# Loads, linear sum and barrier of a masked-difference and quantised feed-forward kernel in another order

**Trace summary.** One profiled execution on the slowest core, in us unless ns is written; L12 is line 12 of the kernel. 1 busy time (PEld: TensorE's weight loads), 2 busy tenths in 40 slices (PEclk: granted clock), 3 DMA queues, 4 the chain that ended last, 5 costly groups with the idle time before them and its releaser, 6 DMA issues.

```text
span 474.2 us, 5886 instructions
## 1 busy us (share of the span) xinstructions
PE 453.2 (96%) x2080; PEld 318.0 (67%) x2088; DVE 310.0 (65%) x449; ACT 311.9 (66%) x384; POOL 2.8 (1%) x12
## 2 busy tenths in 40 slices
PE   6978999999999999999999999999999989999996
PEld 2446686868686868677777777777777868444442
DVE  1477666667575757584848475757575755778885
ACT  1578767676767676767676768585858474355662
POOL 2000000000000000000000000000000000000000
PEclk9979999999999999999999999999999999999999
DMA  8999999999999999999999999999999991983334
GB/s 308 360 413 417 423 415 422 414 423 413 420 415 407 416 414 418 388 420 377 420 395 420 366 417 411 416 396 424 380 424 363 336 364 51 347 362 135 161 148 179
DMA packets 32266, 173.06 MB, mean 365 GB/s; under 512 B 6242, under 2 KB 6370, under 8 KB 15842
## 3 DMA queue, kind: packets, MB, share of 16 engines
q1 hardware_dynamic: 27474, 156.27, 81.6%
q10 hardware_dynamic: 4752, 16.32, 8.9%
HBM read 156.85 MB, written 15.73 MB: 364 GB/s over the span
## 4 chain that ended last, share of the span: by engine, by line
PE 84%; DVE 6%; DMA 4%; SPq 2%; ACT 2%; issue 1%; DVEq 0%
PE dif L375 21%; PE lin L392 13%; PE lin L393 12%; PE lin L394 12%; PE dif L488 5%; PE ab L316 5%; DMA w_raw<-in_w2t 4%; DVE h2t L796 4%; PE ab L358 3%; PE ab L351 3%; PE lin L488 3%; PE ab L488 3%; PE dif L307 1%; ACT ring L538 1%; PE dif L480 1%
## 5 line engine op out<-in xcount | busy, mean ns | idle before, releaser
L538 ACT ACTIVATE ring<-ring_i 128x1024 fp32r<-128x1024 int32 x160 | 162.9, 1052 | 39.2 <-DMA ring_i<-in_mask 38.0
L375 PE MATMUL dif<-ring,xs 128*128 128x512 f32 x512 | 174.5, 423 | 5.5 <-ACT ring L538 2.4
L375 PEld LDWEIGHTS dif<-ring,xs 128*128 128x128 f32 x512 | 90.3, 191 | 31.6 <-ACT ring L538 8.5
L392 PE MATMUL lin<-w_hi,xw 128*128 128x512 f32 x256 | 102.1, 399 | 2.5 <-DVE h2t L796 2.5
L393 PE MATMUL lin<-w_lo,xw 128*128 128x512 f32 x256 | 100.6, 393 | 0.0
L394 PE MATMUL lin<-w_hi,xs 128*128 128x512 f32 x256 | 100.0, 391 | 0.0
L782 DVE TENSOR_SCALAR ring<-ring_i 128x1024 fp32r<-128x1024 int32 x96 | 64.3, 684 | 6.4 <-DMA ring_i<-in_mask 6.0
L392 PEld LDWEIGHTS lin<-w_hi,xw 128*128 128x128 f32 x256 | 48.2, 188 | 18.8 <-DVE h2t L796 8.6
L394 PEld LDWEIGHTS lin<-w_hi,xs 128*128 128x128 f32 x256 | 48.2, 188 | 10.9
L393 PEld LDWEIGHTS lin<-w_lo,xw 128*128 128x128 f32 x256 | 48.2, 188 | 10.5
L789 DVE SCALAR_TENSOR_TENSOR h2t<-dif,coef,h2t 64x1024 f32<-64x1024 f32 x31 | 39.7, 1279 | 2.6 <-ACT h2t L544 1.9
(11 more groups left out here) (105 smaller groups left out, 435.5 us busy)
## 6 DMA issues: line engine op xcount, KB each, us to landing
ring_i<-in_mask SPq DMA_DIRECT2D x128, 1024.0 KB, 12.2
x<-in_x ACTq DMA_DIRECT2D x15, 512.0 KB, 7.9
back<-x_scratch SPq DMA_DIRECT2D x14, 512.0 KB, 10.9
out<-back SPq DMA_DIRECT2D x14, 512.0 KB, 2.6
x_scratch<-x ACTq DMA_DIRECT2D x13, 512.0 KB, 7.6
w_raw<-in_w2t SPq DMA_DIRECT2D x8, 512.0 KB, 15.3
w_words<-in_wqt SPq DMA_DIRECT2D x2, 512.0 KB, 7.8
cond<-in_cond_w SPq DMA_DIRECT2D x32, 16.0 KB, 10.8
```

The costliest lines, as they stand in the source:

```text
L375: mm = pe.matmul(dif[par][:, i, :], lhs, ring[:, t % R, i * HALF:(i + 1) * HALF], start=(c == 0), stop=(c == KC - 1))
L392: pe.matmul(lin[:, i, :], xw[:, k, :], w_hi[:, k, cols], start=(k == 0), stop=False)
L538: nc.scalar.activation(ring[:, t % R, :], ring_i[:, t % R, :], ACT.Copy, scale=2.0, bias=-1.0)\
```

**Old kernel.**

- median of 3 runs: 477.74 us (476.5 to 479.29)
- profiled execution: 476.04 us, span 474.2 us
- PE busy: 453.2 us (96%)
- DVE / ACT busy: 310.0 us (65%) / 311.9 us (66%)
- POOL busy: 2.8 us
- DMA: 173.06 MB, mean 365 GB/s

**Task.**

```python
# x: 32 x 64 x 1024; each sample picks one of 16 conditioning matrices
y = einsum('bct,bcd->bdt', x, W_cond[token])
x = x + autocorrelation_mix(y)              # top lags of the autocorrelation, softmax over them
h = x @ W.T + b                             # linear, f32
h = h + coeff[:, None, None] * einsum('bsi,bio->bso', x, 2 * mask - 1)   # mask: 32 x 1024 x 1024 int32
scale = abs(h).max() / 127                  # one maximum over all of h
out = round(h / scale).int8 @ w_int.T       # integer product
x = x + out.bfloat16 * (scale * w_scale).bfloat16 + bias
```

**Change tried.**

- Loads: the conditioning matrices of pair 0 come ahead of the first mask; masks alternate with the parts of W; the last two parts of W and the bias row follow inside pair 0. Three small loads go from SyncE to ScalarE's queue.
- The head: `w_hi` is cast by GpSimd, not by ScalarE; `w_lo` is made later; the first sum x1 is released in two halves.
- `LEAD` is 3, not 2.
- The linear halves go through bank 0 and bank 1 of `lin` in another order, so that bank 0 is complete three halves ahead of bank 1, and each bank is added to h by itself.
- The last pair: its linear part goes to a bank of `ab` and a bank of `lin`, starts at step 1, and is added to h at steps 11 and 12 and transposed at step 13, without the last sample's difference. That difference, once it is there, is copied from PSUM, transposed and scaled by a product with `both_rows` (two identity blocks times the coefficient), and added to the transposed h. Fewer `keep_warm` products stand there.
- Integer weights of the feed-forward part: three on VectorE and five on ScalarE, in place of five and three.

The diff, cut:

```diff
-LEAD = 2
+LEAD = 3
+HALVES = ((0, 0), (1, 0), (0, 1), (1, 1), (2, 0), (2, 1), (3, 0), (3, 1),
+          (4, 0), (4, 1), (5, 0), (6, 0), (7, 0), (5, 1), (6, 1), (7, 1))
+LOW_DONE = HALVES.index((7, 0))
 DVE_STEPS = (1, 3, 4, 12, 13, 15)
+DVE_FIRST = (1, 13, 15)
+SIGNS_AHEAD = 4
...
+def linear_halves(p, s):
+    if p == LAST - 1 and s >= 5:
+        return [(p, h) for h in ((0, 1), (2,), (3, 4), (5,), (6, 7), (8,), (9, 10), (11,), (12, 13), (14,), (15,))[s - 5]]
+    if s >= 5:
+        return [(p, s - 5)]
+    if s < 4 and p > 0:
+        return [(p - 1, h) for h in ((11,), (12,), (13,), (14, 15))[s]]
+    return []
+LAST_HALVES = {1: (0,), 2: (1,), 3: (2, 3), 4: (4,), 5: (5, 6), 6: (7,), 7: (8, 9), 8: (10,), 9: (11, 12), 10: (13,),
+               11: (14, 15)}
...
-            load_mask(0)
             sp.wait_ge(tok_in, 16)
             sp.wait_ge(pool_const, 2)
-            for pair in range(2):
-                load_cond(pair, 0)
-                load_cond(pair, 1)
+            load_cond(0, 0)
+            load_cond(0, 1)
+            load_mask(0)
+            load_cond(1, 0)
+            load_cond(1, 1)
             load_mask(1)
             load_w(0)
             load_mask(2)
...
             load_w(1)
+            load_mask(3)
             load_w(2)
-            load_mask(3)
+            load_mask(4)
             load_w(3)
...
+            load_mask(5)
             load_w(4)
-            load_mask(4)
             load_w(5)
-            load_w(6)
-            load_mask(5)
-            load_w(7)
...
+                    if p == 0 and s == 1:
+                        sp.dma_start(bias_row[:], bias.rearrange("(a n) -> a n", a=1).broadcast_to([P, L]))\
+                            .then_inc(bias_in, 16)
+                    if p == 0 and s == 3:
+                        load_w(6)
+                        load_w(7)
...
             def linear(p, h):
-                k, i = h // 2, h % 2
-                if h == 0:
-                    wait(pe, h2_sb, p)
+                k, i = HALVES[h]
+                if k == 0:
+                    wait(pe, h2_sb, 2 * p - 1 + i)
...
+                    if s == 13 and p == LAST:
+                        pe.wait_ge(before_last_sb, 2)
+                        pe.wait_ge(ht_sb, 2 * LAST)
+                        for half in range(2):
+                            for c in range(4):
+                                mm = pe.transpose(quarters(half)[:, c, :], h2t[:, LAST, 4 * half + c, :], eye[:])
+                            mm.then_inc(ht_mm, 1)
...
-            keep_warm(12, dif[0][:, 0, :], table)
-            pe.wait_ge(ht_sb, 2 * LAST)
-            for half in range(2):
-                pe.wait_ge(last_h2_sb, half + 1)
-                for c in range(4):
-                    k = 4 * half + c
-                    mm = pe.transpose(quarters(half)[:, c, :], h2t[:, LAST, k, :], eye[:])
-                mm.then_inc(ht_mm, 1)
-            keep_warm(32, dif[0][:, 0, :], table)
+            keep_warm(2, dif[0][:, 0, :], table)
+            pe.wait_ge(rows_sb, 2)
+            for half, there in enumerate([last_dif0_sb, last_dif1_sb]):
+                pe.wait_ge(there, 1)
+                for k in range(4 * half, 4 * half + 4):
+                    mm = pe.matmul(lin[:, half, (k % 4) * C:(k % 4 + 1) * C], last_dif[:, k * P:(k + 1) * P],
+                                   both_rows[:], start=True, stop=True)
+                mm.then_inc(last_t, 1)
+            keep_warm(20, dif[0][:, 0, :], table)
...
             act.wait_ge(sign_used, CHUNKS)
-            act.wait_ge(ht_mm, 2 * LAST)
-            for i in range(2):
-                nc.scalar.activation(h2_of(LAST)[C:P, i * HALF:(i + 1) * HALF], dif[1][0:C, i, :], ACT.Copy,
-                                     scale=coef[0:C, B - 1:B]).then_inc(last_part_sb, 1)
+            nc.scalar.activation(last_dif[:, 0:HALF], dif[1][:, 0, :], ACT.Copy).then_inc(last_dif0_sb, 1)
+            integer_weights(6)
+            integer_weights(7)
...
                 for s in range(STEPS):
-                    if p == 0 and s == 5:
+                    if p == 0 and s == 13:
                         add_bias(0)
-                    if s == 0 and o >= 0:
+                    if s == 0 and 0 <= o < LAST - 1:
                         both_parts(2 * p - 1)
-                    if s == (0 if p == LAST else 4) and o >= 0:
-                        add_linear(o)
-                    convert(STEPS * p + s + LEAD)
-                    if p == 0 and s in (2, 3, 4, 6, 8):
-                        weights_low({2: 3, 3: 4, 4: 5, 6: 6, 8: 7}[s])
+                    if p > 0 or s + LEAD >= SIGNS_AHEAD:
+                        convert(STEPS * p + s + LEAD)
+                    if s == 2 and o >= 0:
+                        add_linear(o, 0)
+                    if s == (4 if p < LAST else 2) and o >= 0:
+                        add_linear(o, 1)
+                    if s == 1 and p == LAST:
+                        both_parts(2 * p - 1)
+                    if p == 0 and s in (2, 3, 5, 6, 10, 11, 14):
+                        weights_low({2: 0, 3: 1, 5: 2, 6: 3, 10: 4, 11: 5, 14: 6}[s])
+                    if p == 1 and s == 0:
+                        weights_low(7)
...
+            dve.wait_ge(sign_used, CHUNKS)
+            nc.vector.tensor_copy(last_dif[:, HALF:L], dif[1][:, 1, :]).then_inc(last_dif1_sb, 1)
+            for half in range(2):
+                ks = slice(4 * half, 4 * half + 4)
+                dve.wait_ge(last_t, half + 1)
+                nc.vector.tensor_tensor(h2t[:, LAST, ks, C:P],
+                                        lin[:, half, 0:4 * C].rearrange("p (k r) -> p k r", k=4),
+                                        h2t[:, LAST, ks, C:P], ALU.add)\
+                    .then_inc(ht_sb, 1)
+            for half in range(2):
+                dve.wait_ge(ht_sb, 2 * LAST + half + 3)
+                abs_max_of(h2t[:, LAST, 4 * half:4 * half + 4, C:P], PAIRS + half)
...
+            for k in range(KC):
+                if k == 0:
+                    pool.wait_ge(table_sb, 4)
+                wait(pool, w_hi_sb, k)
+                pool.wait_ge(w_in[k], 16)
+                nc.gpsimd.tensor_copy(w_hi[:, k, :], w_raw[:, k, :]).then_inc(w_hi_sb, 1)
```

More of the change, by code:

```diff
@@ L63, in by_dve @@
 def by_dve(t):
-    return (t - LEAD) % STEPS in DVE_STEPS
+    return (t - LEAD) % STEPS in (DVE_STEPS if t >= STEPS + LEAD else DVE_FIRST)
 def dve_signs(t):
@@ L139, in adaln_attn_ffn @@
         spare = [over(f"xs{q}", f"spare{q}", [P, 2, L], F32) for q in range(2)]
-        amax_cols = sb("amax_cols", [P, PAIRS + 1], F32)
+        amax_cols = sb("amax_cols", [P, PAIRS + 2], F32)
+        both_rows = sb("both_rows", [P, C], F32)
         wsc, magic = sb("wsc", [P, 1], F32), sb("magic", [P, 1], F32)
@@ L146, in adaln_attn_ffn @@
         both = over("odd", "both", [P, 1], BF16, 32 * 8)
-        fwd_in = over("h2t", "fwd_in", [P, 2 * QT], F32, 15 * 4 * L)
+        fwd_in = over("h2t", "fwd_in", [P, 2 * QT], F32, 11 * 4 * L)
         inv_in = over("h2t", "inv_in", [P, 2 * TAU], F32, 14 * 4 * L)
@@ L160, in adaln_attn_ffn @@
         scaled = over("ring", "scaled", [P, 2, L], BF16, 2 * 4 * L)
+        last_dif = over("ring", "last_dif", [P, L], F32, (W1_SLOT + 1) * 4 * L)
         back = over("w_hi", "back", [P, PAIRS, L], F32)
@@ L202, in adaln_attn_ffn @@
             sem, ["y_mm", "dt_mm", "f_mm", "corr_mm", "flag_mm", "xt_mm", "ht_mm"])
-        sign_used, lin_first, lin_mm = map(sem, ["sign_used", "lin_first", "lin_mm"])
-        mm_done, last_mm = sem("mm_done"), sem("last_mm")
+        sign_used, lin_first, lin_low, lin_mm = map(sem, ["sign_used", "lin_first", "lin_low", "lin_mm"])
+        last_lin, last_t, mm_done, last_mm = map(sem, ["last_lin", "last_t", "mm_done", "last_mm"])
         y_sb, dt_sb, sq_sb, exp_sb, xt_hi_sb, xw_sb, act_sign, dif_sb, w_hi_sb = map(
             sem, ["y_sb", "dt_sb", "sq_sb", "exp_sb", "xt_hi_sb", "xw_sb", "act_sign", "dif_sb", "w_hi_sb"])
-        last_part_sb, wq_act, first_rnd, rnd_sb, acc_sb, last_acc = map(
-            sem, ["last_part_sb", "wq_act", "first_rnd", "rnd_sb", "acc_sb", "last_acc"])
-        y_half = sem("y_half")
+        last_dif0_sb, wq_act, first_rnd, rnd_sb, acc_sb, last_acc = map(
+            sem, ["last_dif0_sb", "wq_act", "first_rnd", "rnd_sb", "acc_sb", "last_acc"])
+        y_half, x1_half = sem("y_half"), sem("x1_half")
         warm_sb, odd_sb, fold_sb, other_sb, gap_sb, clear_sb, flag_sb, top_sb, x1_sb, xb_sb, general = map(
@@ L286, in _ @@
                         sp.dma_start(w_words[1][:], wqt[:, KC // 2:KC, :]).then_inc(wq_in[1], 16)
-            sp.wait_ge(lin_mm, PAIRS)
+            sp.wait_ge(last_lin, 2)
             sp.wait_ge(x1_stored[0], 16 * (X1_KEPT // 2))
@@ L344, in transpose_x1 @@
             def transpose_x1(n):
-                pe.wait_ge(x1_sb, n + 1)
+                if n > 0:
+                    pe.wait_ge(x1_sb, n + 1)
                 if n > 0:
@@ L348, in transpose_x1 @@
```

(145 more changed lines are left out.)

17 lines of the change are left out of this document (5 added, 12 removed).

**Outcome.** Change in run time: -1.3%.

The changed kernel takes 471.28 us (median of 6 runs, 470.8 to 471.69) against 477.37 us (6 runs): ratio 0.9869, 95% interval 0.9849 to 0.9889. It is faster by 6.1 us; 15 us were forecast (463 us, in a range of 457 to 470). The profiled execution took 471.28 us with a span of 469.5 us; the one of before, at 476.04 us, was faster than its own median, so the two spans differ by only 4.7 us.

A forecast was written before the change was run, and what follows sets the result against it. TensorE was taken as the bound through the sixteen pairs, with masks close behind. Head 8, pairs 3 and end 4 us summed to 15 us saved, giving 463 us, range 457 to 470.

The forecast's parts named there:

- The end: From the last difference to the first integer product: 11.4 us to become about 7.4, so 4 us saved.
- The head: Up to the first sum, in pair 1: first difference 4 us earlier, about 4 us fewer waits in pair 0; 8 us.
- The pairs: TensorE's 0.2 us wait per pair for the linear sum goes, 15 times, as bank 0 finishes before bank 1: 3 us.
- The strongest way to the other side: ScalarE waits in order for masks, its evacuations come late, TensorE loses over 1 us per pair: about 481 us; slower 0.05.

**Why the prediction of 463 us was wrong.**

**The cause of what was measured.** The 6.1 us come from the end of the pairs and the barrier alone: the kernel before with nothing but the new end took 471.97 us, ratio 0.9865, while the whole change has 0.9869; the intervals leave room for some 2 us from the rest. The stretch from step 2 of pair 14 to the first integer product fell from 54.89 to 49.11 us.

**The end, forecast 4 us by a barrier of 7.4 us: right.** From the last difference to the first integer product it is 7.67 us (402.11 to 409.78) in place of 11.37. Left out of the sum were the last two pairs, 2.1 us shorter (41.4 us for 43.5). In the kernel before, TensorE stood still there for 0.69 and 1.37 us, for signs that ScalarE and VectorE made behind the sums of pair 14 (its timelines of TensorE and VectorE):

```profile
383.10 0.73 PE L375 MATMUL dif<-ring,xs 128*128 128x512 f32 x2 [0.69 <-ACT ring L538]
385.21 1.20 PE L375 MATMUL dif<-ring,xs 128*128 128x512 f32 x4 [1.37 <-DVE ring L782]
...
383.33 1.23 DVE L796 TENSOR_TENSOR h2t<-lin,h2t 128x1024 f32<-128x1024 f32 x1
```

In the changed kernel the last pair's linear part has banks of its own, so these sums come behind the next signs, and TensorE has no wait left in the two pairs. With the new end alone both waits are gone too, and the two pairs take 41.9 us.

**The head, up to step 2 of pair 1, forecast 8 us: wrong, 3.4 us were lost.** This is the step that failed by most, in three parts. The forecast had 4 us from an earlier first difference and 4 us from fewer waits in pair 0.

- The first difference was to come 4 us earlier, with the conditioning matrices of the first product ahead of the first mask. They landed at 10.54 us, and that product started at 10.67, 0.8 us later than before. From 7.4 to 9.2 us the DMA engines moved 341 packets, all under 512 bytes, and 0.02 MB. The row of that stretch ends with their busy share and GB/s (the zeros are the engines' busy times, the 1.00 is the granted clock):

```profile
7.40:9.20 1.80, 0.00 (x0) 0.00 (x0) 0.00 (x0) 0.00 (x0) 0.00 (x0) 1.00 0.11 11
```

  The coefficient, bias and scale loads, moved to ScalarE's queue at 3.1 us, lie in this stretch with the second matrix. That they held it up is argued from the packets, not tried. The Trainium skill ("DMA: Bandwidth & Descriptors", section "Bandwidth") says that transfers under 64 KB are dominated by their descriptors; the 11 GB/s of this stretch agree.
- TensorE had then stood still for 4.78 us, with fewer unread products ahead of it, and the four matmuls took 3.71 us in place of 1.96, which is the pace of the lower of its two clocks. That trace shows a granted clock of 1.00 there, which 3.71 us do not fit. In a run with the same head, in which only 8 of the 128 partitions of each x1 were stored, the four matmuls stood behind 4.61 us of idle time and took 3.75 us, and the granted clock was 0.50 from their start to their end. The first difference came at 24.77 us, 1.8 us later than before, not 4 us earlier.
- Inside pair 0 the forecast 4 us did come: from the first difference to the conditioned product of step 14 it takes 20.7 us in place of 25.1. TensorE's waits in it are 3.3 us (5.5 before), and the granted clock is 1.00 (0.86 before). But from there to step 2 of pair 1 it takes 12.5 us in place of 6.5: TensorE waited 1.48 and 2.85 us for the low parts of W and ran at a granted clock of 0.65 from 54 to 58 us. VectorE came late to these parts in its fixed order: GpSimd had cast them by 44.75 and 46.01 us, VectorE started on them at 49.18 and 53.41. With both loaded early the last one was cast 15 us ahead, and the 2.85 us stayed; with its low part made one step earlier on VectorE, they became 0.34.

**The head, second error: a gain there would not have counted.** The forecast treated a lead of the head as time saved. With the last low part of W made one step earlier the head was 3.1 us faster, pair 14 came 0.8 us later, and the kernel took 472.23 us (ratio 0.9893). With the last two parts of W loaded early the head was 1.2 us slower still, and pair 14 came at 360.78 us, where the changed kernel has 360.67.

**The pairs, forecast 3 us: 2.5 us over thirteen pairs, but for another reason than the sum gave.** The sum took the wait at 0.2 us a pair, as its row has it; with it gone, and with a step more of lead, a pair went from 23.47 to 22.89 us, 0.58 us. Over thirteen pairs that would be 7.5 us. It lasted until 172 us; then the pairs took about 23.5 us, since the masks came no faster. The premise "TensorE is the bound" was true of the kernel before and not of the changed one, and two runs show it. With 0.49 MB less to store per pair the changed kernel took 467.26 us in place of 471.28, all its later pairs took 22.89 us, and ScalarE's waits for masks fell from 53.1 to 10.3 us; with the old pairs and the new end the same cut changed nothing to speak of (471.36 against 471.97 us; 305.16 us for thirteen pairs in both the cut one and the kernel before). Why the masks fell behind just at 172 us is not shown: the DMA engines moved 415 GB/s from 60 to 170 us and 404 GB/s from 170 to 360 us, in the kernel before as in the changed one.

**The strongest way to the other side, ScalarE standing in order for masks, 481 us:** the mechanism is there, in small. ScalarE waited 53.1 us for masks (38.0 before), and where it stood, TensorE waited 0.2 to 0.6 us in a pair for the copies behind it. It took back some 5 of the 7.5 us that the shorter period could give, and no more. The third step of lead isn't its cause: with two steps the kernel took 470.85 us and the pairs slowed down too, from 195 us on.

**Summed up to the first integer product:** head -3.4, pairs +2.5, last two pairs +2.1, barrier +3.7, together 4.9 us, where 8 + 3 + 4 were forecast.

Left open: what the head would bring with less traffic; whether the small loads, put elsewhere, cost the stream as much there; and whether it is the bytes of the stores of x1 that count or their place among the loads, as the cut took both away. None of these was tried.

**What to carry to other kernels.**

When two limits lie this close (23.47 us a pair by TensorE, about 23.5 by the stream of masks), a cut of one only hands the limit to the other, and a gain ahead of a stream-bound stretch is paid back in waits; what lies behind the last mask, here the barrier, counts in full. A busy share of 1.0 of the DMA engines doesn't tell which of the two binds: the kernel before had 1.01 over its thirteen pairs, and with its pairs and 0.49 MB less in each they took the same 305.16 us. Taking bytes away, with every instruction left in place, does tell.

**What the runs showed of the hardware.**

- The DMA engines gave about 408 GB/s over 300 us with one core running, in the kernel before and after alike (409 and 408). The Trainium skill ("HBM Reference", section "Specifications (TRN2)") gives about 425 GB/s for a core that streams alone; the traces lie 4% below that.
- A stretch of small packets can leave the DMA engines mostly idle: the 341 packets under 512 bytes went at 11 GB/s and a busy share of 0.11 for 1.8 us, while the first mask, issued at 4.85 us, had not landed.
- A short wait can cost more than its row says. TensorE waited 0.18 us for the sum; taken away with the order by banks, it made a pair 0.45 us shorter (23.47 to 23.02 us, two steps of lead in both). The same three rows of TensorE, in the kernel before and in the changed kernel with two steps of lead, show all of it:

```profile
80.83 0.71 PE L375 MATMUL dif<-ring,xs 128*128 128x512 f32 x2
81.72 0.50 PE L392 MATMUL lin<-w_hi,xw 128*128 128x512 f32 x1 [0.18 <-DVE h2t L796]
82.06 0.40 PE L393 MATMUL lin<-w_lo,xw 128*128 128x512 f32 x1
```

```profile
82.82 0.71 PE L407 MATMUL dif<-ring,xs 128*128 128x512 f32 x2
83.36 0.39 PE L424 MATMUL lin<-w_hi,xw 128*128 128x512 f32 x1
83.60 0.39 PE L425 MATMUL lin<-w_lo,xw 128*128 128x512 f32 x1
```

  From the first row's start to the third's it takes 1.23 us with the wait and 0.78 us without. Where nothing waits, each row starts before the one ahead of it ends; behind the wait, that overlap of 0.17 us is lost, and the third row follows the second after 0.34 us in place of 0.24.
